# TensorE's attention loop covers two more steps at each end, with the output buffers' semaphore raised by four ahead of it

### What does this kernel compute?

```python
# x (4, 64, 56, 56), cls_tok (1, 1, 64)
qkv = xt @ w1.T + b1                          # shifted 4x4 windows, 8 heads of 8 channels
wei = einsum('bhijpe,bhijqe->bhijpq', Q, K) / scale + pos_emb[...]   # + masks of the shift
out = einsum('bhijpq,bhijqe->bhijpe', softmax(wei), V)
h = out @ w2.T + b2
h = concatenate([cls_tok, h], axis=1)
h = h + linear_attention(layernorm(h))        # gram-matrix form, no softmax
h = h + mixture_of_8_experts(layernorm(h))    # top 2 of 8, hidden width 256
```

### Which lines change?

The helper's written-out lead shrinks from 8 steps to 6, and its number of passes now counts up to the last step in which the stage with the smallest lag (2) still has a group: 12 passes over steps 6 to 29, with steps 30 to 33 written out behind them. In step 6 av works on group 0, where the old condition "from group 2 on" could not be told apart inside a loop. So the semaphore, renamed `o_free`, is raised by four by a memset on VectorE ahead of everything, and av waits for 2g + 2 in every group.

```diff
         def attn_steps(stages, loop, body=4):
 
             depth = max(lag for _, lag in stages)
-            lead = 8
+            lead = 6
...
-            trips = (AB - lead) // body
+            trips = (AB + min(lag for _, lag in stages) - lead) // body
...
                 nc.vector.memset(vx[u], 0.0).then_inc(S["zeroed"], 1)
+            nc.vector.memset(pad[:, :], 0.0).then_inc(S["o_free"], 4)
...
-                                            ALU.subtract).then_inc(S["o_lo"], 1)
+                                            ALU.subtract).then_inc(S["o_free"], 1)
...
             def av(g, u):
                 pe.wait_ge(S["px_ready"], g + 1)
                 pe.wait_ge(S["v_lo"], g + 1)
-                if past(g, 2):
-                    pe.wait_ge(S["o_lo"], g * 2 - 2)
+                pe.wait_ge(S["o_free"], g * 2 + 2)
...
-            pe.wait_ge(S["o_lo"], 2 * AB)
+            pe.wait_ge(S["o_free"], 2 * AB + 4)
```

More of the change, by code:

```diff
@@ L193, in swin_linattn_moe @@
                  "qk_done v_done s_done o_done v_hi v_lo sc_ready max_ready shift_ready exp_ready sum_ready rec_ready "
-                 "norm_ready pt_ready pt_hi pt_lo px_ready o_hi o_lo sbias zeros "
+                 "norm_ready pt_ready pt_hi pt_lo px_ready o_hi o_free sbias zeros "
                  "h_done h_ready lstats lmean lveps lrstd lnorm lhi llo t_done t_copied g_done "
```

### Where does the old version spend its time?

How to read it: one execution, slowest core, us unless ns; L and a number is a source line. 1 busy time by engine, 2 the same in 40 slices (tenths; PEclk the granted TensorE clock), 3 DMA queues, 4 the chain that set the end, 5 groups by cost and what they waited for, 6 DMA issues and landing times.

```text
span 731.0 us, 40405 instructions
## 1 busy us (share of the span) xinstructions
PE 636.0 (87%) x16428; PEld 489.2 (67%) x16428; DVE 598.5 (82%) x1786; ACT 504.7 (69%) x1132; POOL 513.2 (70%) x694
## 2 busy tenths in 40 slices
PE   3698999999997767755999999999999999999995
PEld 2587887888787756644566666666666666666665
DVE  3564577777975569983999999999999999999994
ACT  3664587888975224541787888788887888878884
POOL 5453476767663236661688888888888888888887
PEclk9999955757665555555999999999999999999998
DMA  6022211211110000000000000000000000000000
GB/s 175 30 65 70 68 38 45 63 38 45 52 31 18 4 1 1 1 0 1 2 10 18 9 7 7 7 14 7 7 7 7 14 7 7 7 14 8 9 9 13
DMA packets 22377, 17.15 MB, mean 23 GB/s; under 512 B 14377, under 2 KB 20010, under 8 KB 22314
## 3 DMA queue, kind: packets, MB, share of 16 engines
q1 hardware_dynamic: 22314, 16.27, 8.5%
HBM read 9.84 MB, written 3.21 MB: 18 GB/s over the span
## 4 chain that ended last, share of the span: by engine, by line
PE 36%; POOL 20%; DVE 18%; issue 17%; ACT 7%; POOLq 1%; DMA 1%; DVEq 0%; SPq 0%; ACTq 0%
PE ps L922 10%; POOL yc L487 10%; PE ps L908 10%; POOL acc L493 8%; DVE ln_n L325 4%; DVE hl L854 4%; PE ps L892 4%; ACT hh L613 2%; DVE smax L301 2%; PE ps L873 2%; POOL xt L335 2%; ACT ye L621 2%; DVE h L734 1%; ACT xa L602 1%; PE ps L875 1%
## 5 line engine op out<-in xcount | busy, mean ns | idle before, releaser
L854 DVE SCALAR_TENSOR_TENSOR hl<-ps,hh 128x512 f16<-128x512 f32 (+1 forms) x400 | 258.8, 666 | 6.2 <-ACT hh L613 2.7
L613 ACT ACTIVATE hh<-ps 128x512 f16<-128x512 f32 (+1 forms) x400 | 233.0, 587 | 37.7 <-PE ps L1046 37.2
L1061 PEld LDWEIGHTS ps<-f_h,hh 128*128 128x128 f16 x1600 | 147.4, 98 | 75.3 <-DVE hl L854 37.9
L1061 PE MATMUL ps<-f_h,hh 128*128 128x64 f16 x1600 | 181.9, 193 | 17.7 <-DVE hl L854 17.6
L1063 PE MATMUL ps<-f_h,hl 128*128 128x64 f16 x1600 | 182.0, 193 | 0.0
L1062 PE MATMUL ps<-f_l,hh 128*128 128x64 f16 x1600 | 182.0, 193 | 0.0
L1062 PEld LDWEIGHTS ps<-f_l,hh 128*128 128x128 f16 x1600 | 143.9, 98 | 20.0
L1045 PE MATMUL ps<-xa,w_h 128*128 128x512 f16 (+1 forms) x400 | 151.2, 378 | 0.0
L487 POOL TENSOR_TENSOR yc<-ye,comb 128x256 f32<-128x256 f32 (+1 forms) x200 | 130.2, 651 | 29.2 <-ACT ye L621 11.4
L1046 PE MATMUL ps<-xb,w_l 128*128 128x512 f16 (+1 forms) x400 | 150.6, 377 | 0.0
L1063 PEld LDWEIGHTS ps<-f_h,hl 128*128 128x128 f16 x1600 | 144.2, 98 | 0.0
(11 more groups left out here) (147 smaller groups left out, 1401.4 us busy)
## 6 DMA issues: line engine op xcount, KB each, us to landing
xf<-in_x SPq DMA_DIRECT2D x24, 224.0 KB, 3.7
xv<-xs SPq DMA_DIRECT2D x28, 112.0 KB, 2.0
out_dram<-acc SPq DMA_DIRECT2D x24, 128.0 KB, 2.0
stage<-in_f SPq DMA_DIRECT2D x12, 128.0 KB, 3.3
xf<-in_x SPq DMA_DIRECT2D x8, 112.0 KB, 2.6
stage<-in_fb SPq DMA_DIRECT2D x4, 128.0 KB, 3.4
late_consts<-in_late SPq DMA_DIRECT2D x1, 357.0 KB
score_tables<-in_tables SPq DMA_DIRECT2D x1, 344.0 KB, 5.7
```

Source lines behind the costliest of these rows:

```text
L613: nc.scalar.activation(hh[e % 2][:, m, 0:n], z_src(e, m, n), ACT.Relu).then_inc(S["h_hi"], 1)
L854: nc.vector.scalar_tensor_tensor(hl[e % 2][:, m, 0:n], z_src(e, m, n), 0.0, hh[e % 2][:, m, 0:n], ALU.max, ALU.subtract).then_inc(S["h_lo" ...
L1061: nc.tensor.matmul(dst, hi, f2_h[:, f * NM + m, :], start=False, stop=False, skip_group_check=True)
```

### What were the times without the change?

| | before |
|---|---|
| median of 3 runs | 729.22 us (728.85 to 729.28) |
| the profiled execution's own time | 732.81 us |
| its span | 731.0 us |
| TensorE busy | 636.0 us (87%) |
| VectorE busy | 598.5 us (82%) |
| ScalarE busy | 504.7 us (69%) |
| GpSimd busy | 513.2 us (70%) |
| attention stage, first Q/K matmul to the last av | 8.71 to 258.66 us |

### What happened to the run time?

Change in run time: -1.3%.

The kernel after takes 721.31 us (median of 4 runs, 717.19 to 725.38) against 729.25 us before (4 runs, 728.85 to 731.11); the ratio is 0.9869, 95% interval 0.9833 to 0.9904. A second measurement, 6 runs on another occasion, gave 719.24 us against 729.36 us, ratio 0.985 (0.9825 to 0.9874). So 8 to 10 us are gone.

The account below looks back on a forecast made before the run. The prediction took TensorE to bound the attention stage until 258.66 us, so time saved in its steps comes off the end. Savings of 4.3 + 2.2 + 1.3 = 7.8 us gave 721.4 us, range 717.8 to 724.8.

Parts of the forecast that it names:

- Written-out steps wait for instructions: Attention steps outside repeated passes: "issue" waits taken as instructions arriving late when code runs for the first time; no size alone.
- The pair at the end: Steps 28 and 29, written out in 18.37 us: moving them into the loop saves 2.5 to 4.3 us, likelier the latter.
- the wait behind it: The 2.19 us wait ahead of the remaining written-out steps: about 2.2 us more off.
- the predicted 6.5 us: End of the attention: 4.3 us from steps 28 and 29 looped plus 2.2 us from the wait after them.
- The head gives 1.3 us: Steps 8 and 9 become a repeated pass and lose waits of 0.75 and 0.58 us; the 1.94 us wait stays.
- a rise of the clock within the head: Head, where the clock sits at its low level: an earlier rise could add two to four us, outside the sum.
- The later waits of the tail stay: Remaining written-out steps at the end: their later waits stay; a tail limited by fetching could give back two us.
- The memset and the extra wait cost nothing that matters: The memset and av's extra wait: no cost that matters, as the buffers are long free.
- The shifted loop may meet the low clock more often: Loop passes, strongest way to slower: seven more low passes cost 12.6 us, about 734 us; chance of slower 0.03.

Follow-up runs that it names:

- run 684: Not a follow-up run: "run" is a verb here, and 684 is the number of matmuls in most passes of the loop, in 13.7 to 16.5 us.

### Why was the prediction right, and where its sizes were off?

**The main cause.** TensorE's instructions arrive late where code runs for the first time, and the change makes four steps of 342 matmuls (8, 9, 28 and 29) part of a repeated pass of the loop. The times at which the packets of instructions landed show it. In the profiles of all kernels they come every 3.3 to 5.1 us where code runs for the first time, and almost none comes while the loop repeats (before, none from 77.3 to 217.8 us; after, none from 75.9 to 228.4 us). From step 6 to the end of the attention the eight profiles have 71 waits of 0.3 us or more in which TensorE waited for nothing that the profile shows ("issue"), besides those between two passes, and every one of the 71 ended 1.2 to 1.6 us after such a packet had landed, which chance would not do with packets this far apart. The 2.19 us wait of the kernel before, for instance, ended at 235.32 us, and a packet had landed at 233.81 us. The 0.44 to 0.58 us between two passes are another thing: all but the first of each kernel come more than 13 us behind the last packet.

The times follow the number of packets. With two more steps written out at each end the kernel took 738.5 us and fetched 55 packets of instructions; before, 729.2 us and 44; with the change, 721.3 us and 33; with one end changed alone, 725.2 us (end) and 725.9 us (head) and 39. The long waits go where a step becomes part of a repeated pass, and come in most steps that are written out or run for the first time. They are not the whole price: of the 6.4 us that the profiles show at the end, 3.1 us are the pace of the matmuls, at a lower granted clock.

**"Written-out steps wait for instructions" held**, and the price per step can be read from the matmuls of each stretch and its time: behind the loop's exit the kernel before ran 1473 matmuls from 214.76 to 258.66 us, 33.6 per us; with two more steps written out it ran 2157 from 199.62 to 261.38 us, 34.9 per us; most passes of the loop run 684 in 13.7 to 16.5 us, 41 to 50 per us, and a pass in which both steps run at the slower pace takes 18.4 us, 37 per us. A written-out step of 342 matmuls thus takes about 10 us, a looped one mostly 7 to 8 us and 9.2 us at worst.

The Trainium skill, "Runtime: NRT & Kernel Launch", section "Instruction fetch mechanics", says that instructions are refilled in 16 KiB blocks of 256, that TensorE's memory for them holds 2048, and that the next block is fetched while the current one runs, so that crossing a block is mostly hidden. The size agrees with the trace: 11 packets fewer carry 0.18 MB less, 16 KB each, for 2736 instructions. "Mostly hidden" does not: the longest wait in the written-out end of each kernel here was 1.4 to 2.2 us. The same section says that a taken branch out of the pages at hand forces a fetch, and that kernels, partly for this reason, prefer full unrolling; a pass of this loop has 2 x 684 = 1368 instructions, and from one repeated pass to the next the traces show about 0.5 us and, between 75.9 and 228.4 us of the kernel after, no packet, so here the measurement speaks for the loop.

**"The pair at the end" (steps 28 and 29) "saves 2.5 to 4.3 us, likelier the latter, and the wait behind it 2.2 us."** In the profiles it did: 18.37 us fell to 14.12 us, and the 2.19 us wait was gone, 6.4 us together. The waits of the kernel before in these steps were 0.64, 1.16 and 2.19 us; the first two from its chain of waits:

```profile
219.65 0.64 issue
...
222.59 1.16 issue
```

These 4.0 us are gone, against one new wait of 0.61 us for ScalarE in the kernel after; the other 3.1 us are the pace of the matmuls, which goes with the granted clock. Windows of TensorE over steps 28 and 29 show how: first the kernel before, to the first wait, over the waits, and behind them; then after, step by step, with step 30, the first written-out one:

```profile
214.70:219.60 4.90, 4.84 (x175) 3.77 (x175) 4.38 (x10) 3.91 (x10) 3.02 (x4) 0.77 0.09 27
219.60:223.80 4.20, 2.41 (x137) 2.23 (x137) 4.20 (x12) 3.29 (x7) 2.35 (x3) 0.59 0.01 4
223.80:233.10 9.30, 9.30 (x382) 8.11 (x381) 4.53 (x11) 5.51 (x12) 2.89 (x3) 0.50 0.07 19
```

```profile
211.00:218.00 7.00, 6.70 (x342) 5.57 (x342) 6.65 (x15) 5.58 (x13) 4.70 (x6) 0.74 0.05 16
218.00:225.40 7.40, 6.80 (x349) 5.59 (x342) 6.21 (x16) 6.29 (x15) 3.27 (x4) 0.73 0.05 17
225.40:232.00 6.60, 6.57 (x246) 6.48 (x250) 5.24 (x14) 2.16 (x7) 2.89 (x3) 0.50 0.07 21
```

Before, the granted clock was 0.77 until the waits came and 0.50 behind them, and it stayed there; step 29 had no wait inside it and yet took 9 us. In the loop the same work was done at 0.73 to 0.74. In the kernel before the order of events suggests that the waits bring the clock down, but the kernel after speaks against it as the only cause: its clock is 0.50 from the first written-out step on (last row), and its first issue wait of the end comes only at 233.47 us. What takes the clock down behind the loop is open. Part of the 6.4 us may not be the change's, as the profiled execution of before was 3.6 us longer than its median: with only the semaphore's memset and wait put in, the same two steps with their wait took 19.71 us, 0.85 us less than before. By the timed runs, the end's share was 5.3 us (the whole change less the head alone, on one chip) and 4.5 us with the end changed alone, so the predicted 6.5 us was too large by 1 to 2 us.

**"The head gives 1.3 us", the waits of 0.75 and 0.58 us in steps 8 and 9.** This term was too small, and the reason given for it held only in part: the 0.58 us were the step from the first pass to the second, and 0.52 us remain at that place in the kernel after. With the head changed alone (the loop over steps 6 to 27 in place of 8 to 27) the kernel took 725.9 us beside 729.7 us, and on another occasion 724.5 beside 729.4 us: 3.8 to 4.9 us. The waits that went were about 1.1 us (in steps 8 and 9 there were 0.29, 0.75 and 0.58 us before and 0.52 us after). Most of the rest is a gain that the prediction named but did not count, a rise of the clock within the head: with the head alone, steps 8 and 9 fell from 20.2 to 16.3 us in both profiles, as step 9 took 7.3 us in place of 9.5 us (whole change) or 10.9 us (before). Why both profiles of the whole change have 18.43 us there, 1.7 us less than before, with the same instructions up to that point, is open.

**"The later waits of the tail stay"** was half right: the issue waits behind step 30 fell from 4.5 us (0.38, 1.61, 1.44 and 1.05 us) to 3.0 us (1.37, 0.29 and 1.35 us), and the stretch by 1.6 us.

So by the timed runs a head sized 2.5 to 3.6 us too small and an end sized 1 to 2 us too large made a sum of 7.8 us, close to the 7.9 us of the first measurement and below the 10.1 us of the second; that it came so close was in part luck. The two profiles of the whole change split the gain otherwise: 1.7 us in steps 8 and 9, 6.4 to 6.5 us in steps 28 and 29 with the wait, and 1.3 to 1.6 us behind them. How much each end gives when both are changed is not settled by these runs.

**"The memset and the extra wait cost nothing that matters" held:** with nothing but these two put in, the kernel took 729.8 us, ratio 0.9994.

**"The shifted loop may meet the low clock more often"** did not decide the time. The number of slow steps may be part of the spread of the runs, which for the kernel after reached from 715.8 to 725.4 us, but that is not shown: its two profiled executions had two and three of them and took 721.62 and 721.12 us. In steps 12 to 25 each kernel had 2 to 5 steps of 8.9 to 9.5 us among steps of 6.7 to 7.5 us, most often six steps apart, and most of them without a wait: two in the first profile of after (102.64 us for the stretch), three before (104.90 us), five in the first profile of the head alone (109.01 us). Three came in the second profile of the unchanged kernel after, so the number belongs to the run, not to the change. The Trainium skill, "TensorE: Matmul & The Clock Gate", section "What's actually happening", says that the clock gate's watch does not start with the kernel, and so its switching point varies from run to run; the differing places of the slow steps agree with that.

### What carries over to other kernels?

Where TensorE has many small matmuls, straight code has a price: here 34 to 35 matmuls per us against 41 to 50 in most passes of a loop that repeats. Look for "issue" waits of 0.4 to 2 us in the chain that end just behind an instruction packet (here 1.2 to 1.6 us), next to the packet count of the instruction queues, and move prologue and epilogue steps into the loop; here 2 to 2.5 us for each step. To do that, make conditions such as "from group 2 on" true from the start with a semaphore that is raised beforehand, which cost nothing that could be measured here (729.8 us against 729.7 us).

### What did the runs show of the hardware beyond that?

In the head the granted clock of the record and the pace of the matmuls disagree. Windows of the kernel with only the head changed, steps 8, 9 and 10:

```profile
56.00:65.00 9.00, 8.98 (x343) 7.83 (x344) 4.20 (x10) 5.22 (x12) 4.47 (x5) 1.00 0.37 94
65.00:72.30 7.30, 6.79 (x342) 5.61 (x343) 5.17 (x14) 5.36 (x12) 4.47 (x5) 0.83 0.15 52
72.30:81.30 9.00, 8.99 (x343) 7.83 (x344) 6.03 (x15) 6.22 (x15) 4.47 (x5) 0.50 0.38 95
```

The first and the third row have the same 343 matmuls in the same 9.0 us, one with a granted clock of 1.00 and the other of 0.50, and the faster step between them has 0.83. In the second profile of this same kernel step 8 again took 8.96 us, with 0.50 on record. So the 1.00 of the head is not to be read as the full 2.4 GHz; the length of an equal group of matmuls (3.09 or 1.87 us for the scores of one step) tells the level there.
